# Last cross attention: projections in 12-bit parts, and another route for the last key

## What was changed

Keys and values: context and weights are split into a rounded part (type F32R, written by ScalarE) and the rest (subtracted by GpSimd), and each f32 product becomes three F32R products, hi x hi, lo x hi and hi x lo. Last key: GpSimd multiplies its probabilities with the scale, sets them out in a 128 x 128 tile with a block for each row group, VectorE transposes that tile in blocks, and one product with a `VX` of 128 partitions replaces the two small ones. GpSimd also scales the last of the four rows of probabilities. `VX` is filled by 16 transfers per 8 batches where there were 4. The tile `o` takes its bank in `values`, no longer in `turn`.

```diff
 def keys(b):                                  # TensorE
-    a = ctxT[b % 4]
-    w.wait_ge(c_in[b % 4].at(b // 4 + 1))
+    a = cp[b % 3]
+    w.wait_ge(w_lo.at(2))
+    w.wait_ge(c_lo.at(b + 1))
...
-        t = matmuls(e, z[:, m * 256:(m + 1) * 256], [(wk[:, c, m * 128:(m + 1) * 128], a[:, c, :]) for c in range(2)])
+        t = three(e, z[:, m * 256:(m + 1) * 256], [([h[:, c, m * 128:(m + 1) * 128] for h in wkp], [h[:, c, :] for h in a])
+                                                   for c in range(2)])
...
 def turn(b):                                  # TensorE
     w.wait_ge(probs.at(b + 1))
+    w.wait_ge(probs_3.at(b + 1))
...
-    z = take("o", b)
-    e.transpose(z[0:4, 128:256], P[b % 3][:, :, 256], ident[:]).then_inc(*p_turn.up())

 def values(b):                                # TensorE
-    for m in range(2):
-        e.matmul(z[:, m * 64:(m + 1) * 64], VX[q % 2][:, b % 8, m, :], Pt[b % 2][:, 64 * m:64 * m + 64], start=m == 0,
-                 stop=False, skip_group_check=True)
+    z = take("o", b)
+    w.wait_ge(r_in[q % 2].at(16 * (q // 2 + 1)))
+    w.wait_ge(Pt_ok.at(b + 1))
+    e.matmul(z[:, 0:128], VX[q % 2][:, b % 8, :], Pt[b % 2][:], start=True, stop=False, skip_group_check=True)
...
+def lower(b):                                 # GpSimd
+    w.wait_ge(c_hi.at(b + 1))
+    if b >= 3:
+        w.wait_ge(v_ps.at(b - 2))
+    e.tensor_tensor(cp[b % 3][1][:], ctxT[b % 4][:], cp[b % 3][0][:], ALU.subtract).then_inc(*c_lo.up())
+def divide(b):                                # GpSimd
+    m0, t = sm[:, b % 3, 0, :], tail[b % 2]
+    w.wait_ge(sums.at(b + 1))
+    e.tensor_tensor(t[:], P[b % 3][:, :, 256], m0, ALU.mult).then_inc(*tail_p.up())
+    w.wait_ge(tail_p.now())
+    w.wait_ge(block_ok.at(1))
+    if b >= 2:
+        w.wait_ge(Pt_ok.at(b - 1))
+    e.tensor_tensor(ptl[b % 2][:].rearrange("p (j c) -> p j c", j=4)[:, :, 0:4], t[:].unsqueeze(1).to_broadcast([128, 4, 4]),
+                    block[:].unsqueeze(2).to_broadcast([128, 4, 4]), ALU.mult).then_inc(*ptl_ok.up())
+    e.tensor_scalar(P[b % 3][:, 3, 0:256], P[b % 3][:, 3, 0:256], m0[:, 3:4], None, ALU.mult).then_inc(*probs_3.up())
-    ticks(64, {0: queries, 3: bias}, order)
+    ticks(64, {0: lower, 1: queries, 3: divide, (3, "bias"): bias}, [3, (3, "bias"), 1, 0])

 def divide(b):                                # VectorE
-    for r in range(4):
-        t = e.tensor_scalar(P[b % 3][:, r, :], P[b % 3][:, r, :], m(0)[:, r:r + 1], None, ALU.mult)
+    for r in range(3):
+        t = e.tensor_scalar(P[b % 3][:, r, 0:256], P[b % 3][:, r, 0:256], m(0)[:, r:r + 1], None, ALU.mult)
 def turn(b):                                  # VectorE
-    w.wait_ge(p_turn.at(3 * b + 2))
...
+    w.wait_ge(ptl_ok.at(b + 1))
+    e.transpose(Pt[b % 2][:], ptl[b % 2][:]).then_inc(*Pt_ok.up())
+    w.wait_ge(p_turn.at(2 * b + 2))

+def upper(b):                                 # ScalarE
+    w.wait_ge(c_in[b % 4].at(b // 4 + 1))
+    if b >= 3:
+        w.wait_ge(v_ps.at(b - 2))
+    copy_act(e, cp[b % 3][0][:], ctxT[b % 4][:]).then_inc(*c_hi.up())
 def turn(b):                                  # ScalarE
...
-    w.wait_ge(p_turn.at(3 * b + 3))
-    copy_act(e, Pt[b % 2][:], banks.of(("o", b))[0:4, 128:256]).then_inc(*PT_act.up())
-ticks(64, {1: keys, 2: power, 4: turn}, [4, 2, 1])
+ticks(64, {0: upper, 1: keys, 2: power, 4: turn}, [4, 2, 0, 1])
```

More of the change, by code:

```diff
@@ L3751, in l3_xattn @@
         bo, brow, bb, am, tlT, vall = T("bo", [1, 256]), T("brow", [1, 256]), T("bb", [128, 256]), T("am", [128, 2]), T("tlT", [128, 2, 64]), T("vall", [64, 256])
+        wkp, wvp = [[T(f"w{n}{h}", [128, 2, 256], F32R) for h in ("hi", "lo")] for n in "kv"]
+        cp = [[T(f"ctx{h}{k}", [128, 2, 256], F32R) for h in ("hi", "lo")] for k in range(3)]
         ctxT, qT, kTt = [T(f"ctxT{k}", [128, 2, 256]) for k in range(4)], T("qT", [128, 2, 2048]), T("kTt", [128, 2, 64])
         QX, kT = [T(f"QX{k}", [128, 2, 2, 32]) for k in range(3)], [T(f"kT{k}", [128, 2, 257]) for k in range(2)]
-        V, VX = [T(f"V{k}", [128, 2, 256]) for k in range(6)], [T(f"VX{k}", [4, 8, 2, 128]) for k in range(2)]
-        P, PT, Pt = [T(f"P{k}", [128, 4, 257]) for k in range(3)], [T(f"PT{k}", [128, 2, 512]) for k in range(2)], [T(f"Pt{k}", [4, 128]) for k in range(2)]
+        V, VX = [T(f"V{k}", [128, 2, 256]) for k in range(6)], [T(f"VX{k}", [128, 8, 128]) for k in range(2)]
+        P, PT, Pt = [T(f"P{k}", [128, 4, 257]) for k in range(3)], [T(f"PT{k}", [128, 2, 512]) for k in range(2)], [T(f"Pt{k}", [128, 128]) for k in range(2)]
+        tail, block, ptl = [T(f"tail{k}", [128, 4]) for k in range(2)], T("block", [128, 4]), [T(f"ptl{k}", [128, 128]) for k in range(2)]
         sm, oT = T("sm", [128, 3, 3, 4]), [T(f"oT{k}", [128, 2, 128]) for k in range(2)]
@@ L3764, in l3_xattn @@
             S("y_ps"), S("x_bias"), S("x"), S("dve_step"))
+        w_hi, w_lo, c_hi, c_lo = S("w_hi"), S("w_lo"), S("ctx_hi"), S("ctx_lo")
+        probs_3, block_ok, tail_p, ptl_ok, Pt_ok = S("p_norm_3"), S("block"), S("p_tail"), S("p_blocks"), S("Pt")
         order = [6, 5, 2, 4, 3, 1, 0]
@@ L3769, in freed @@
             what, i, n = key[0], key[1], key[-1]
-            if what == "o":
-                w.wait_ge(PT_act.at(2 * i + 2))
             w.wait_ge({"q": lambda: (q_act if n else q_dve).at(i + 1), "kt": lambda: kt_ok.at(2), "tail": lambda: t_ok.at(1),
                        "fold": lambda: b_ok.at(1), "bias": lambda: bb_ok.at(1), "k": lambda: kT_ok.at(i + 1),
-                       "v": lambda: v_ok.at(i + 1), "T": lambda: PT_dve.at(i + 1) if n else PT_act.at(2 * i + 1),
+                       "v": lambda: v_ok.at(i + 1), "T": lambda: (PT_dve if n else PT_act).at(i + 1),
                        "o": lambda: oT_ok.at(i + 1), "y": lambda: xs.at(i + 1)}[what]())
@@ L3789, in rows @@
                 w.wait_ge(t_ok.at(1))
-                w.wait_ge(zero.at(2))
+                w.wait_ge(zero.at(4))
                 if g >= 2:
                     w.wait_ge(o_ps.at(8 * g - 8))
-                for r in range(4):
-                    load(e, r_in[g % 2], VX[g % 2][r:r + 1, :, :, 32 * r:32 * r + 32],
-                         vall[8 * g:8 * g + 8, :].rearrange("b (m d) -> b m d", m=2)[:, :, 32 * r:32 * r + 32])
+                for j in range(4):
+                    for r in range(4):
+                        f = j // 2 * 128 + 32 * r
+                        load(e, r_in[g % 2], VX[g % 2][32 * j + r:32 * j + r + 1, :, 32 * r:32 * r + 32], vall[8 * g:8 * g + 8, f:f + 32])
             for b in range(64):
                 if b >= 4:
-                    w.wait_ge(v_ps.at(b - 3))
+                    w.wait_ge(c_lo.at(b - 3))
                 load(e, c_in[b % 4], ctxT[b % 4][:], A["ctxT"][b][:, 0:256].rearrange("(c p) s -> p c s", p=128))
@@ L3840, in keys @@
                 for kt in range(2):
-                    t = matmuls(e, z[:, kt * 256:(kt + 1) * 256], [(a[:, c, kt * 128:(kt + 1) * 128], wv[:, c, :]) for c in range(2)])
+                    t = three(e, z[:, kt * 256:(kt + 1) * 256], [([h[:, c, kt * 128:(kt + 1) * 128] for h in a], [h[:, c, :] for h in wvp])
+                                                                 for c in range(2)])
                 t.then_inc(*v_ps.up())
@@ L3863, in turn @@
                     t.then_inc(*p_turn.up())
-                z = take("o", b)
-                e.transpose(z[0:4, 128:256], P[b % 3][:, :, 256], ident[:]).then_inc(*p_turn.up())
             def values(b):
                 p, v, q = PT[b % 2], V[b % 6], b // 8
-                z = banks.of(("o", b))
-                w.wait_ge(PT_act.at(2 * b + 2))
+                z = take("o", b)
+                w.wait_ge(r_in[q % 2].at(16 * (q // 2 + 1)))
+                w.wait_ge(Pt_ok.at(b + 1))
+                e.matmul(z[:, 0:128], VX[q % 2][:, b % 8, :], Pt[b % 2][:], start=True, stop=False, skip_group_check=True)
+                w.wait_ge(PT_act.at(b + 1))
                 w.wait_ge(PT_dve.at(b + 1))
                 w.wait_ge(v_ok.at(b + 1))
-                w.wait_ge(r_in[q % 2].at(4 * (q // 2 + 1)))
-                for m in range(2):
-                    e.matmul(z[:, m * 64:(m + 1) * 64], VX[q % 2][:, b % 8, m, :], Pt[b % 2][:, 64 * m:64 * m + 64], start=m == 0,
-                             stop=False, skip_group_check=True)
                 for m in range(2):
@@ L3898, in pool @@
             barrier(K, w)
-            for k in range(2):
-                e.memset(VX[k][:], 0.0).then_inc(*zero.up())
+            for a in VX + ptl:
+                e.memset(a[:], 0.0).then_inc(*zero.up())
             w.wait_ge(mark["w"])
+            for n, (a, h) in enumerate(((wk, wkp), (wv, wvp))):
+                w.wait_ge(w_hi.at(n + 1))
+                e.tensor_tensor(h[1][:], a[:], h[0][:], ALU.subtract).then_inc(*w_lo.up())
+            def lower(b):
[3 more added lines that the diff above has]
+                e.tensor_tensor(cp[b % 3][1][:], ctxT[b % 4][:], cp[b % 3][0][:], ALU.subtract).then_inc(*c_lo.up())
```

(21 more changed lines are left out.)

## The computation

```python
x = x + _L3_xattn_ref(_layernorm(x), ctx, ctx, Wq, bq, Wk, bk, Wv, bv, Wo, bo)
# q = ln(x) Wq' + bq;  k = ctx Wk' + bk;  v = ctx Wv' + bv      ctx: 64 x 257 x 256
# p = softmax(q k' / 4) for each head;  out = concat(p v) Wo' + bo
```

## Where the time went without the edit

| | before |
|---|---|
| time, median of 3 | 3779.59 us |
| profiled execution: its own time / span of the trace | 3792.68 / 3790.9 us |
| busy TensorE, VectorE, ScalarE, GpSimd | 90%, 57%, 34%, 24% |
| window 3150 to 3250 us, in this function: busy TensorE, VectorE, ScalarE, GpSimd | 94.72, 62.54, 47.88, 10.34 us of 100 |
| granted TensorE clock in that window | 1.00 |

### Its profile

One profiled execution on the slowest core, in us unless ns is written; L12 is line 12 of the kernel. 1 busy time (PEld: TensorE's weight loads), 2 busy tenths in 40 slices (PEclk: granted clock), 3 DMA queues, 4 the chain that ended last, 5 costly groups with the idle time before them and its releaser, 6 DMA issues.

```text
span 3790.9 us, 92569 instructions
## 1 busy us (share of the span) xinstructions
PE 3426.5 (90%) x39372; PEld 2774.3 (73%) x39372; DVE 2143.7 (57%) x5316; ACT 1278.9 (34%) x3193; POOL 900.4 (24%) x1393
## 2 busy tenths in 40 slices
PE   7988749988998889999999789889999999998996
PEld 6876647547986667777777577778888777776895
DVE  5756553356665165555555567654444466666467
ACT  5863101323212223333333443232232244445111
POOL 6657124122022332222222333100000111001102
PEclk9989769999997989999999899989999999998997
DMA  5620248531021321111110100021221111111000
GB/s 155 183 72 3 92 150 269 166 125 47 3 79 63 88 77 46 46 46 46 47 48 19 54 2 3 3 91 62 89 73 62 46 41 38 38 39 58 3 3 26
DMA packets 209995, 246.43 MB, mean 65 GB/s; under 512 B 18132, under 2 KB 189904, under 8 KB 206640
## 3 DMA queue, kind: packets, MB, share of 16 engines
q1 hardware_dynamic: 202096, 230.27, 19.1%
q0 software_dynamic: 7488, 10.23, 1.5%
HBM read 221.46 MB, written 18.61 MB: 63 GB/s over the span
## 4 chain that ended last, share of the span: by engine, by line
PE 71%; DVE 15%; issue 6%; ACT 3%; POOL 3%; DMA 1%; SPq 0%; ACTq 0%; POOLq 0%; DVEq 0%
PE psum L189 44%; PE psum L3621 10%; PE psum L991 2%; DVE l3x_P L3966 2%; PE psum L3100 1%; PE psum L963 1%; PE psum L3862 1%; PE psum L3201 1%; PE psum L3169 1%; PE psum L976 1%; DVE l3x_V L3949 1%; DVE l2a_ss L1649 1%; POOL l0a_ms L1191 1%; PE psum L3110 1%; DVE g_xn L258 1%
## 5 line engine op out<-in xcount | busy, mean ns | idle before, releaser
L3621 PE MATMUL psum<-l2f_hhi,l2f_whi 128*128 128x512 f32 x512 | 199.2, 389 | 0.0
L3621 PE MATMUL psum<-l2f_hlo,l2f_whi 128*128 128x512 f32 x512 | 199.2, 389 | 0.0
L3621 PE MATMUL psum<-l2f_hhi,l2f_wlo 128*128 128x512 f32 x512 | 199.2, 389 | 0.0
L245 POOL TENSOR_SCALAR g_rs<-g_mv 128x4 f32<-128x4 f32 x24 | 5.2, 218 | 778.2 <-DVE g_mv L378 777.7
L189 PE MATMUL psum<-l2x_kT,l2x_Qp 128*128 128x257 f32 x768 | 179.2, 383 | 2.6 <-ACT g_xn L3513 2.6
L189 PE MATMUL psum<-g_xn,l2x_tok 128*128 128x384 f32 x512 | 177.7, 489 | 1.4 <-ACT g_xn L3522 1.4
L189 PEld LDWEIGHTS psum<-l2x_kT,l2x_Qp 128*128 128x128 f32 x768 | 142.0, 191 | 21.7 <-issue 3.0
L3675 DVE CAST l2f_hhi<-l2f_tmp 128x512 fp32r<-128x512 f32 x96 | 41.0, 427 | 201.4 <-ACT l2f_tmp L3738 200.3
L189 PEld LDWEIGHTS psum<-g_xn,l2x_tok 128*128 128x128 f32 x512 | 93.3, 190 | 56.9 <-issue 2.6
L3949 DVE COPY l3x_V<-psum 128x512 f32<-128x512 f32 x64 | 44.3, 691 | 159.6 <-PE psum L189 159.6
L389 DVE TENSOR_TENSOR g_x<-g_x,psum 128x256 f32<-128x256 f32 x128 | 53.0, 415 | 132.2 <-PE psum L189 129.1
(11 more groups left out here) (854 smaller groups left out, 10079.2 us busy)
## 6 DMA issues: line engine op xcount, KB each, us to landing
l2f_raw<-L2f_h SPq DMA_DIRECT2D x64, 512.0 KB, 3.2
l0f_w<-L0f_w SPq DMA_DIRECT2D x23, 1024.0 KB, 8.0
l0x_ctxT<-ctxT SPq DMA_DIRECT2D x64, 257.0 KB, 2.8
l1x_ctxT<-ctxT SPq DMA_DIRECT2D x64, 257.0 KB, 6.0
l0x_ctok<-ctx SPq DMA_DIRECT2D x64, 256.0 KB, 3.0
l1x_ctok<-ctx SPq DMA_DIRECT2D x64, 256.0 KB
l2x_cT<-ctxT SPq DMA_DIRECT2D x64, 256.0 KB, 2.7
l2x_tok<-ctx SPq DMA_DIRECT2D x128, 128.0 KB, 2.8
```

The costliest lines, as they stand in the source:

```text
L3621: t = e.matmul(z, a, b, start=c == 0 and u == 0, stop=c == 7 and u == 2)
```

## On the chip

The edit saved 1.5% of the run time.

The changed kernel takes 3726.57 us (median of 4 runs, 3717.23 to 3729.54), against 3779.52 us for the kernel before in the same comparison: a ratio of 0.9849, interval 0.9835 to 0.9864. That is 53 us less. In the profiled execution the span is 3727.8 us and its own time 3729.54 us.

A forecast was written before the change was run, and what follows sets the result against it. TensorE was taken to bound the round: 7.05 - 1.07 = 6.0 us, so 64 rounds save about 1.05 us each, 67 us, less a few for waits; from 3779.6 us this gave 3718 us, range 3697 to 3745.

The forecast's parts named there:

- TensorE sets the pace: Per-batch round: TensorE's work bounds it at 7.05 us, falling to 6.0, with a loop through three engines close behind.
- 0.57 us for the products: Key and value projections: 24 matmuls in 12-bit parts take 2.88 us, 0.57 us less per round.
- 0.4 for the last key's products: Last key: four small products of 0.65 us become one of about 0.25 us, saving 0.4 us per round.
- 0.1 for the narrow transpose: Last key: dropping its narrow transpose on TensorE saves another 0.1 us per round, an estimate.
- just under: Loop from scores through maximum, exponentials and key copy to the next scores: 5.7 us, below TensorE's 6.0 us round.
- 4.12 + 0.85 forecast: Maximum's start to key copy's end takes 4.12 us; ScalarE's added rounding of 512 columns costs at most 0.85 us.
- The forecast's danger: GpSimd slowed beside VectorE to 8.2 us a round, about 3853 us; strongest way to a slower kernel, chance 0.04.
- 3.3 were forecast: GpSimd's subtraction, scaling, blocks and old work together take 3.3 us per round, hidden.
- the 1.45 estimated: GpSimd's new subtraction of 512 columns takes 1.45 us, twice a 0.73 us addition of 256.
- about replaces: VectorE: its new block transpose costs about as much as the row it no longer scales.

The follow-up runs named there:

- 255: Changed kernel with VectorE scaling columns 0 to 254 of its three rows instead of 256 columns; 3727.70 us, ratio 0.9846.
- 257: Kernel before with only the key and value products in 12-bit parts, where VectorE's scaling has 257 columns; 3779.41 us, ratio 0.9984.

## Review

### Why the time came out as forecast, and for another reason

**The main cause.** The 53 us come from the moment at which the tile o takes its PSUM bank; the last key's new route made it free to move. Before, the narrow transpose of the last key wrote into that bank, so it was taken at the end of the transposes. Four banks go round: behind o came k, v and the first four transposes, and the second four got the bank that o had held and waited until VectorE had read the o of the batch ahead. VectorE comes to that only after it has copied the values just projected and divided the probabilities. So in each round the key and value products, VectorE's 2.5 us and the second transposes stood one behind the other: 6.79 us, although TensorE's work is less. With the last key's new route nothing of it is left in that bank, o is taken in the product with the values, ahead of both transposes; its bank then goes to the values v, the last products of the round, and VectorE's part runs beside TensorE. With the new route alone, products in f32, the kernel took 3717.8 us, its function 422.1 us of 481.5; with that one bank taken as before, everything else of the route kept, it took 3767.0 us and 472.1 us. So 50.0 of the route's 59.4 us come with the bank, the other 9.4 us with the rest of the route. The products in parts then took 7.1 us back: the function of the changed kernel is 429.2 us long. The bank alone in the kernel before was not tried: the narrow transpose needs it there. It would hardly give all of the 50 us: with the old small products (0.43 us more) and the narrow transpose (0.11) TensorE's own 5.94 us a round would be about 6.5, an estimate from these rows.

**The forecast's time.** It said 3718 us within 3697 to 3745; measured were 3726.57. The sum is right within 9 us, but two of its steps are wrong and nearly cancel, which is luck: for the last key's route it had 32 us (64 rounds of 0.5), and the function became 59 us shorter by it; for the products in parts it had 37 us, and they cost 7.

**The step that failed: "TensorE sets the pace".** The forecast took the round, 7.05 us in its working, as TensorE's work and subtracted from it what was cut: 0.57 us for the products, 0.4 for the last key's products, 0.1 for the narrow transpose. A round was a chain through two engines, 6.79 us of which only 4.24 were TensorE's. The last key's four small products were not on it: they ran from 3202.99 to 3203.64 us, while VectorE copied the values (3203.10 to 3203.79). With the new route and the bank as before, the chain was 6.70 us: 0.09 less, about the 0.11 us of the narrow transpose. The 0.4 us bought nothing by themselves; they count only since the bank no longer holds the transposes back and TensorE's own work makes up the chain. The bank is not in the sum at all, though the chain of waits of the kernel before names VectorE's reading of o ahead of the second transposes.

**The parts.** The products came out as said: 24 of them take 2.87 us, forecast 2.88, for 3.46. The forecast's 37 us for them (64 x 0.57) did not come. In the kernel before, the parts alone gave 3779.4 us, a ratio of 0.9984 whose interval reaches 1.0, and a function 6.8 us shorter: VectorE's division, in the same chain, had taken 1.14 us and now took 1.14, 1.34, 2.20 and 1.74 in four rounds, held up by GpSimd's work. On top of the last key's route they gave nothing either: 3726.6 us with them and 3717.8 without, a round of 6.29 us for 6.16. Without them TensorE works almost without a gap, 5.94 us a round; with them its work falls to 5.42 us (2.87 + 0.22 + 0.62 + 0.69 + 1.02), and it waits 0.75 to 1.0 us ahead of the scores in three rounds of four. To both, the output projection adds 0.86 us in every fourth round; with the parts, the scores behind it do not wait.

**Where the parts' gain went.** The forecast had the loop from the scores through the maximum, the exponentials and the key copy at 5.7 us, "just under" TensorE's round. Inside, its lengths held: the maximum began at 3195.09 us and the key copy ended at 3199.79, 4.70 us with the rounding, against 4.12 + 0.85 forecast. Missing was that the maximum itself starts late. After the last key products at 3198.30 us VectorE copies the values, divides and reads o, and starts the maximum only at 3201.51, 3.21 us later; the division takes 1.93 us of it because the first scaling stands still while GpSimd subtracts. Those four pieces close over two rounds: 3.21 us, 4.70 to the end of the key copy, 0.10 to the scores, and 4.58 of TensorE (0.69 + 1.02 + 2.87) are 12.59 us, 6.30 a round; the trace has 12.63 from the scores at 3193.71 to those at 3206.34 us. With GpSimd's subtraction cut to 2 of 512 columns the first scaling fell from 1.41 to 0.35 us and the kernel to 3714.2 us, a round of 6.14. The function was 9.6 us shorter, so this hold-up costs about 10 of the 44 us between the 37 forecast and the 7 lost. ScalarE's rounding, 0.64 us ahead of the key copy, is in the same loop; put behind the key copy it gave 0.07 us a round, although the hold-up became rare with it, as the key products then waited for the later subtraction. No run took the rounding and the subtraction away together with the products kept; how the rest divides among these is open.

**GpSimd.** The forecast's danger was a GpSimd two and a half times slower beside VectorE. No row of the kernel before gave that factor, and it did not come: GpSimd is busy 51.95 of 100 us, 3.27 us a round where 3.3 were forecast, and its subtraction takes 1.27 us, less than the 1.45 estimated. The one that waited was VectorE. It was also wrong that VectorE's block transpose (0.30 us) "about replaces" the row given away: beside GpSimd's work the three rows take as long as four did, 1.17 us with the new route and the old bank, against 1.14.

### What to carry to other kernels

Before work is taken off a busy engine, follow the chain of waits through one full round: only what stands in it counts, and a round can be a chain through two engines though one of them is 95% busy. A buffer that is taken early for a small side product ties its next use to the reader of the last one; ask of each bank in the rotation who must have read it, and move the taking as late as it goes. Where two engines' new work overlaps in time, price the engine that will wait, not only the one that got the work; and ask where the new work pushes the old.

### What the runs showed of the hardware

VectorE's f32 scaling of one row, 0.35 us alone, took 1.41 us when it started with GpSimd's subtraction of 512 columns (1.27 us, from 3199.14): it ended 0.15 us after it. A round earlier the first scaling began 0.20 us ahead of the subtraction and took 0.35 us; the second, which began 0.07 us after the subtraction, was held up:

```profile
3192.97 1.28 POOL L3917 TENSOR_TENSOR l3x_ctxlo<-l3x_ctxT,l3x_ctxhi 128x512 fp32r<-128x512 f32 x1 [3.19 <-ACT l3x_ctxhi L200]
3193.04 1.36 DVE L3998 TENSOR_SCALAR l3x_P<-l3x_P,l3x_sm 128x256 f32<-128x256 f32 x1
```

The longest was 1.43 us with 256 columns and with 255, 1.36 with 257. The Trainium skill (SBUF — State Buffer, "Who interferes with whom") says that a VectorE instruction in a mode with two ports, which tensor_scalar can enter, contends with GpSimd for a port pair as a lock: whoever issues first has it for its whole instruction, and the other blocks. The subtraction's rows agree; that the scaling runs in that mode no run shows. Beside GpSimd's own scaling of 256 columns the delay was smaller. With the new route and the old bank:

```profile
3201.40 0.95 POOL L3935 TENSOR_SCALAR l3x_P<-l3x_P,l3x_sm 128x256 f32<-128x256 f32 x1
3201.49 0.56 DVE L3985 TENSOR_SCALAR l3x_P<-l3x_P,l3x_sm 128x256 f32<-128x256 f32 x1
```

VectorE's third scaling came second here too, but took 0.56 us and ended 0.31 us ahead of GpSimd's; the three took 1.17 us and not 0.88. That is no block for the whole of the other, and its reason is open.
